# Last stage of a two-layer decoder: weights and decay table built earlier, another order of work per group

## The chip, the core and the metric

The kernel runs on one core of one Trainium2 chip. Its engines each have a queue of their own and run beside each other: TensorE (PE) multiplies matrices and transposes, VectorE (DVE), ScalarE (ACT) and GpSimd (POOL) work element by element, SyncE (SP) issues the transfers. They meet at semaphores alone. The metric is the time of one execution on the device in microseconds (us); the median of several executions counts.

## The reference

The input `x` has 32 sequences of 64 positions and 256 channels (2048 tokens). Six sublayers follow one another, each added to `x` and normalised over the channels. The change is in the last two and at the border to them:

```
x = _layernorm(x + _L1_attn_ref(x, ...))           # self-attention, 16 heads
x = _layernorm(x + _L1_xattn_ref(32, 64, 256, w, u, x, ctx_2048))
x = _layernorm(x + _L1_ffn_ref(x, wq_gate, s_gate, wq_up, s_up, wq_down, s_down))
...
def step(carry, kv_t):                             # _L1_xattn_ref, over the 64 positions
    p, q, o = carry
    no = jnp.maximum(o, u + kt)
    y = (exp(o - no) * p + exp(u + kt - no) * vt) / (exp(o - no) * q + exp(u + kt - no))
    no2 = jnp.maximum(w + o, kt)
    return ((exp(w + o - no2) * p + exp(kt - no2) * vt, exp(w + o - no2) * q + exp(kt - no2), no2), y)
...
W = (wq - 128.0) * scale                           # _L1_ffn_ref: integer weights, hidden width 704
out = (silu(x @ Wg.T) * (x @ Wu.T)) @ Wd.T
```

The first is called the mix here (a recurrence with a decay `w` and a bonus `u` per channel), the second the gated product with its down product.

## The kernel before

Each sublayer is a block of the program with its own queue order for each engine, written out by hand; the last block holds the mix and the gated product together (`wkv_and_ffn`). `X` lies in SBUF as 16 tiles of 128 tokens.

**Self-attention** (`self_attention`, tiles named `d_...`) runs slots: slot t starts tile t and carries the tiles before it through later steps, down to t - 5. The slots 16 to 20 start no new tile; they empty the pipeline. On DVE a slot's order is: `on` of tile t - 4 (L1482, L1483), row maxima and differences of t - 2 (L1489, L1494), `kB` of t - 1, `qkb` and its product of t, `sums` of t - 4 with its statistics (L1519, L80 to L94), and `X` of t - 5 (L108). Between `on` and `sums` of one tile lie POOL's `ob` (L1457), a transpose and the output product on PE.

**The last block** (tiles `e_...`) takes the tokens in five groups g of 4, 4, 4, 2 and 2 tiles, channels on the partitions in two halves c. The integer weights (`f_zq_in`, `f_zq_down`) were loaded long before. At its start DVE clears `o`, builds `wtab` (the decay `w` in each place, L1854 to L1858) and later `w_in` (gate and up weights less 128, L1943); POOL builds `w_down` (L1819, L1821). ACT takes nothing before `wtab` is there (`act.wait_ge(tabled, 1)`). For each group:

- PE's `front(g, c)` transposes `X` into `tp`, ACT's `keep_k` copies it out, DVE's `front` runs the scan of maxima (L1866) and two gaps, ACT's `exponentials` makes four factors from them, POOL's `times_v` multiplies by v, DVE's `back_scans`, `back_sums`, `back_divide`, `back_quotient` give y (L1878 to L1906).
- PE's `mixed_rows` transposes y, DVE's `mix(g)` adds it to `X` and takes statistics, POOL's `scales` raises them to the power -0.5 (L116), ACT's `apply_mix` writes `X`.
- PE's `transpose_x`, ACT's `keep_x` (L1771): the input `xT` of the gated product. In the turn of the next group: PE's `gate_up` for six slices ft of the hidden width (L1691, called gate product ft below), ACT's `gated` (silu, L1778), DVE's `product` (L1915), PE's `down` (L1703, for all tiles of a group), and a turn later DVE's `ffn` (sum and statistics), POOL's `scales`, ACT's `apply_ffn` (L1763).

Two PSUM buffers serve the gate products: gate product ft waits for `gated` of ft - 2, its up half for `product` of ft - 2. Nothing passes anything else in an engine's queue: the order of the code is the order of the work.

Of the kernel before, what the change touches and what calls it, by code (L numbers as in the profile page):

```python
# [1269 lines left out]
def self_attention(nc, shared, X, aps, operands):  # L1270
# [10 lines left out]
    with ctx:  # L1281
# [159 lines left out]
        def _(pool):  # L1441
# [4 lines left out]
            def slot(t, par):  # L1446
# [13 lines left out]
                if there(t):  # L1460
# [11 lines left out]
        def _(dve):  # L1472
# [96 lines left out]
def wkv_and_ffn(nc, shared, X, aps, operands, out):  # L1569
# [3 lines left out]
    with ctx:  # L1573
# [4 lines left out]
        q_in, sc_in, q_down, sc_down, wu = operands.dst  # L1578
        wtab = sb("wtab", [P, KT, WB, L])
# [71 lines left out]
        def _(pe):  # L1651
# [75 lines left out]
            down(G - 1)  # L1727

        @block.scalar
        def _(act):  # L1730
            nc.scalar.preload_act_table(ACT.Exp)
            act.wait_ge(consts, 3)
            act.wait_ge(tabled, 1)
# [8 lines left out]
            def exponentials(g, c):  # L1742
# [332 lines left out]
```

## Time and profile before

| | us |
|---|---|
| three runs: median (lowest to highest) | 1358.27 (1355.87 to 1358.32) |
| the profiled execution | 1355.37 |
| its span | 1353.8 |
| busy: PE, DVE, ACT, POOL | 1113.5, 915.1, 663.7, 544.8 |
| last block, from the start of its first instructions | 1133.5 to the end |

The times in the rows count from the start of the span. A row of the timeline is: start, duration, engine, line, operation, result and operands, shapes, how many instructions; in brackets how long the engine had been idle before it, and whose result ended that. "PEclk" is the clock granted to TensorE as a share of full speed: 1.00 is 2.4 GHz, 0.50 is 1.2 GHz.

### The profile page before, as it was taken

The page shows a single profiled execution, that of the slowest core. Times are in us where ns is not written, and L with a number is a line of the kernel's source. Part 1 is how long each engine was busy: PE and PEld are TensorE (multiplying, and loading weights), DVE is VectorE, ACT ScalarE, POOL GpSimd, SP SyncE. Part 2 cuts the span into 40 slices and gives each one's busy share as a digit, 9 for nine tenths or more (in the row PEclk, how much of TensorE's full clock was granted, in tenths as well). Part 3 has the DMA queues.
Part 4 walks back from the last instruction along what each step waited for, and adds up shares of the span by engine and source line. Part 5 has one row for each costly group of instructions (what it writes and reads, how often), then busy time and mean ns, then how long its engine had stood idle before and what let it go on. Part 6 is the DMA issues. An engine that isn't in the chain of part 4 may idle for free. (4 is left out here: it accounts for less than half of the span.)

```text
span 1353.8 us, 21493 instructions
## 1 busy us (share of the span) xinstructions
PE 1113.5 (82%) x6851; PEld 658.1 (49%) x6866; DVE 915.1 (68%) x1840; ACT 663.7 (49%) x1320; POOL 544.8 (40%) x512
## 2 busy tenths in 40 slices
PE   6999999999969999999984577764788883189986
PEld 2564563654644445444542355553365552035455
DVE  3436426335237999999996588994677776887671
ACT  3434425334327888888862355564244433444442
POOL 2313304314144545554530678873444543212110
PEclk9999999999969999999997799997899996589999
DMA  8000000000020000000003000000000000000000
GB/s 331 1 1 0 0 0 0 0 0 0 0 112 6 9 8 4 7 8 8 4 1 123 10 1 0 0 1 0 0 1 1 1 1 16 21 11 24 24 16 16
DMA packets 10613, 26.06 MB, mean 19 GB/s; under 512 B 1856, under 2 KB 5056, under 8 KB 9792
## 3 DMA queue, kind: packets, MB, share of 16 engines
q1 hardware_dynamic: 9984, 21.97, 4.5%
q10 hardware_dynamic: 576, 3.41, 0.6%
q8 instruction: 30, 0.49, 0.2%
q14 instruction: 23, 0.19, 0.0%
HBM read 23.28 MB, written 2.10 MB: 19 GB/s over the span
## 5 line engine op out<-in xcount | busy, mean ns | idle before, releaser
L824 DVE TENSOR_REDUCE b_nmax<-b_sp 128x2 f32<-128x512 f32 x256 | 168.8, 682 | 27.0 <-PE b_sp L593 26.2
L733 ACT ACTIVATE b_pt<-b_tp 128x512 f32<-128x512 f32 x256 | 139.1, 595 | 32.0 <-PE b_tp L605 31.7
L445 DVE TENSOR_TENSOR a_t<-a_proj,a_cosT 128x512 f32<-128x512 f32 x80 | 55.1, 689 | 115.5 <-ACT a_rot L381 115.3
L288 PE MATMUL a_proj<-a_xT,a_wq 128*128 x256 | 118.9, 602 | 0.0
L330 PE MATMUL a_accp<-a_wo,a_og 128*128 128x256 f32 x512 | 118.2, 384 | 0.0
L790 POOL TENSOR_TENSOR b_lo_part<-b_hi,b_xlo_rows 128x512 f32<-128x512 bf16 x64 | 67.3, 1051 | 106.7 <-ACT b_hi L718 106.7
L330 PEld LDWEIGHTS a_accp<-a_wo,a_og 128*128 128x128 f32 x512 | 95.3, 190 | 23.6 <-issue 12.0
L421 POOL TENSOR_TENSOR a_qr<-a_t 128x512 f32<-128x512 f32 x64 | 81.2, 1268 | 61.8 <-DVE a_t L446 61.8
L593 PE MATMUL b_sp<-b_qks 32*128 32x256 bf16 x512 | 85.1, 277 | 8.5 <-DVE b_nmax L824 7.3
L380 ACT COPY a_rot<-a_proj 64x512 f32<-64x512 f32 x80 | 46.6, 583 | 83.7 <-PE a_proj L288 81.5
L797 POOL TENSOR_TENSOR b_qks<-b_lo_part,b_xf 128x512 bf16<-128x512 f32 x64 | 82.0, 1281 | 13.3 <-POOL b_lo_part L790 10.5
L394 ACT COPY a_og<-a_op 128x256 f32<-128x256 f32 x128 | 38.4, 386 | 96.8 <-PE a_op L320 96.7
L288 PEld LDWEIGHTS a_proj<-a_xT,a_wq 128*128 128x128 f32 x256 | 46.7, 190 | 59.0 <-issue 57.4
L1169 POOL TENSOR_TENSOR c_h<-c_h 128x512 f32<-128x512 f32 x48 | 62.8, 1309 | 30.7 <-DVE c_h L1249 27.4
L446 DVE TENSOR_TENSOR a_t<-a_rot,a_sinT 128x512 f32<-128x512 f32 x80 | 73.7, 921 | 0.0
L643 PE MATMUL b_outp<-b_os,b_xgather 128*64 128x256 f32 x256 | 70.7, 400 | 2.5 <-ACT b_os L725 2.1
L629 PE MATMUL b_pvp<-b_pt,b_vs 128*32 128x256 f32 x1024 | 71.0, 396 | 1.8 <-ACT b_pt L733 1.8
L605 PE MATMUL b_tp<-b_qm,b_qks 32*128 32x256 bf16 x512 | 62.9, 274 | 0.8 <-ACT b_pt L733 0.7
L421 POOL TENSOR_TENSOR a_kr<-a_t 128x512 f32<-128x512 f32 x16 | 20.3, 1270 | 105.2 <-PE a_scp L308 57.9
L711 ACT ACTIVATE b_xf<-b_projp,b_xbias_qk 128x256 f32<-128x256 f32 x128 | 53.8, 471 | 17.2 <-PE b_projp L672 15.9
L1170 POOL TENSOR_TENSOR c_h<-c_h 128x512 f32<-128x512 f32 x48 | 61.8, 1287 | 0.0
L457 DVE TENSOR_TENSOR a_sc<-a_scp,a_decay 128x512 f32<-128x512 f32 x32 | 21.8, 681 | 54.4 <-PE a_scp L308 54.4
(245 smaller groups left out, 2500.1 us busy)
## 6 DMA issues: line engine op xcount, KB each, us to landing
a_wq<-in_wqT SPq DMA_DIRECT2D x4, 512.0 KB, 8.8
a_wo<-in_woT SPq DMA_DIRECT2D x1, 2048.0 KB, 13.8
X<-in_x SPq DMA_DIRECT2D x1, 2048.0 KB, 21.9
b_cs<-in_ctx SPq DMA_DIRECT2D x16, 128.0 KB, 2.1
a_xT<-in_xT SPq DMA_DIRECT2D x1, 1536.0 KB, 17.7
e_v<-in_ctxT SPq DMA_DIRECT2D x6, 256.0 KB, 2.8
out<-X SPq DMA_DIRECT2D x3, 512.0 KB, 4.2
f_zq_in<-in_zq_in SPq DMA_DIRECT2D x1, 1408.0 KB, 7.1
```

What stands on the lines that cost most here:

```text
L288: ins = nc.tensor.matmul(ps[:, :], w[:, kt, e0:e0 + DH], xT[:, kt, ds(i * ST_TOK, ST_TOK)], start=(kt == 0), stop=(kt == KT - 1))
L330: ins = nc.tensor.matmul(accp[t // 2][:, (t % 2) * D:(t % 2 + 1) * D], og[:, g % 2, hh, t * P:(t + 1) * P], wo[:, g * GROUP + hh, :], star ...
L421: nc.gpsimd.tensor_tensor(dst, t1[:, m % 2, :], t2[:, m % 2, :], ALU.add).then_inc(rope_done, 1)
L446: nc.vector.tensor_tensor(t2[:, m % 2, :], rot[:, m % 2, :], sinT[:, :], ALU.mult).then_inc(t_ready, 1)
L593: ins = nc.tensor.matmul(sp_[n % 2][:, qt * D:(qt + 1) * D], qks[r, j % 4, 0, qt * P:(qt + 1) * P], qks[r, j % 4, 1, :], start=True, stop= ...
L605: ins = nc.tensor.matmul(tp[hh % 2][:, kt * D:(kt + 1) * D], qks[r, (j - ago) % 4, 1, kt * P:(kt + 1) * P], qm[r, (j - ago) % 2, :], start ...
L629: ins = nc.tensor.matmul(pvp[STRIP * hh:STRIP * (hh + 1), 0:D], vs[:, (j - 2) // 4 % 2, kt, par * CH + half * HALF + hh, :], pt[:, j % 2, ...
L643: ins = nc.tensor.matmul(outp[S * par:S * (par + 1), k * D:(k + 1) * D], gather[:, half, k, :], os_[:, j % 2, :], start=(half == 0 and k = ...
L733: nc.scalar.activation(pt[:, j % 2, hh, :, :].rearrange("p k n -> p (k n)"), tp[hh % 2][:, :], ACT.Exp, scale=float(DC) ** -0.5).then_inc( ...
L790: nc.gpsimd.tensor_tensor(lo_part[:, j % 2, :, :], hi[:, j % 2, :, :], lo_rows[:, :].rearrange("p (k a) -> p k a", a=1).broadcast_to([P, 2 ...
L797: nc.gpsimd.tensor_tensor(qks[:, j % 4, :, :], lo_part[:, j % 2, :, :], xf[:, j % 2, :, :], ALU.add)\
L824: nc.vector.tensor_reduce(nmax[:, j % 2, n, :], sp_[n % 2][:, :].rearrange("p (q n) -> p q n", q=QT), AX.X, ALU.max, negate=True).then_inc ...
```

## The change

It does two things. `wtab`, `w_in` and `w_down` become tiles of an object `LateTables`, allocated before self-attention (`t_...`), and are built by DVE and POOL at the ends of self-attention's slots 16 to 20; `o` is no longer cleared in full. And the order inside a group's turn is another one on PE, ACT and DVE.

```
+class LateTables:
...
+    def on_vector(self, dve, t):
+        if t == TILES:
+            self.operands.wait(dve)
+            nc.vector.memset(self.wtab[:], 0.0).then_inc(self.tabled, 1)
+        if t == TILES + 1:
+            dve.wait_ge(self.tabled, 1)
+            for c in range(KT):
+                ins = nc.vector.tensor_scalar(self.wtab[:, c, :, :], self.wtab[:, c, :, :], wu[:, 0, c:c + 1], None, ALU.add)
+            ins.then_inc(self.tabled, 1)
+        if t in (TILES + 2, TILES + 3):
+            w = t - TILES - 2
+            nc.vector.tensor_scalar(self.w_in[:, w, :, :], q_in[:, w, :, :], ZERO_POINT, None, ALU.subtract).then_inc(self.w_ready, 1)
+        if t == TILES + 4:
+            dve.wait_ge(self.tabled, 2)
+            nc.vector.memset(self.wtab[:, :, :, 0:1], 2 * LOG_ZERO).then_inc(self.tabled, 1)
+    def on_pool(self, pool, t):
+        if t == TILES:
+            self.operands.wait(pool)
+            nc.gpsimd.tensor_scalar(self.w_down[:, :, :], q_down[:, :, :], ZERO_POINT, None, ALU.subtract).then_inc(self.wd_ready, 1)
+        if t == TILES + 1:
+            pool.wait_ge(self.wd_ready, 1)
+            nc.gpsimd.tensor_tensor(self.w_down[:, :, :], self.w_down[:, :, :], ...
...
@@ PE, the turn of group g
                 if g > 0:
-                    for ft in range(3, ZT - 1):
-                        gate_up(g - 1, ft)
+                    gate_up(g - 1, 3)
                 mixed_rows(g)
                 if g > 0:
-                    gate_up(g - 1, ZT - 1)
-                    down(g - 1)
+                    gate_up(g - 1, 4)
+                    gate_up(g - 1, 5)
+                    down(g - 1, 0)
                 transpose_x(g)
+                if g > 0 and tiles(g - 1) > 2:
+                    down(g - 1, 1)
...
@@ ACT, the turn of group g (cuts is the first half of exponentials before: two Relu)
                 if g > 0:
-                    for ft in range(3, ZT):
-                        gated(g - 1, ft)
+                    gated(g - 1, 3)
                 if g + 1 < G:
-                    nc.scalar.preload_act_table(ACT.Exp)
+                    cuts(g + 1, 0)
+                if g > 0:
+                    gated(g - 1, 4)
+                    gated(g - 1, 5)
+                if g + 1 < G:
+                    if g > 0:
+                        nc.scalar.preload_act_table(ACT.Exp)
                     exponentials(g + 1, 0)
                 apply_mix(g)
                 if g + 1 < G:
+                    cuts(g + 1, 1)
                     exponentials(g + 1, 1)
                 keep_x(g)
...
@@ DVE, the start of the last block
-            operands.wait(dve)
-            link(nc.vector.memset(o[:], 0.0))
-            for c in range(KT):
-                ins = nc.vector.tensor_scalar(wtab[:, c, :, :], o[:, c, :, :], wu[:, 0, c:c + 1], None, ALU.add)
-            link(ins)
-            nc.vector.memset(wtab[:, :, :, 0:1], 2 * LOG_ZERO).then_inc(tabled, 1)
-            dve.wait_ge(tabled, 1)
+            link(nc.vector.memset(o[:, :, :, 0:1], 0.0))
+            dve.wait_ge(tables.tabled, 3)
...
```

**DVE, the end of self-attention.** What stood from slot 17's `X` of tile 12 to the end of slot 18 before:

```order
L108 TENSOR_SCALAR X<-d_sums,d_mv 128x256
L1482 RECIPROCAL d_rden<-d_o_p 128x16
L1483 TENSOR_TENSOR d_on<-d_o_p,d_rden 128x256
L1519 TENSOR_TENSOR d_sums<-d_kT_p,d_xb 128x256
L80 BN_STATS d_stats<-d_sums 128x6
```

And now, with the same instructions some lines further down in the file:

```order
L108 TENSOR_SCALAR X<-d_sums,d_mv 128x256
L1593 TENSOR_SCALAR t_wtab<-t_wtab,f_wu 128x520 x2
L1483 RECIPROCAL d_rden<-d_o_p 128x16
L1484 TENSOR_TENSOR d_on<-d_o_p,d_rden 128x256
L1520 TENSOR_TENSOR d_sums<-d_kT_p,d_xb 128x256
```

The two adds stand between two steps of the pipeline that empties. In the same way the clearing of `t_wtab` stands behind slot 16's `X`, one `t_w_in` behind that of slot 18, the other behind slot 19's.

**PE, the turn of group 1, from gate product 3 on.** Before:

```order
L1691 MATMUL e_gp<-e_xT,e_w_in 128x512 x2
L1691 MATMUL e_up<-e_xT,e_w_in 128x512 x2
L1691 MATMUL e_gp<-e_xT,e_w_in 128x512 x2
L1691 MATMUL e_up<-e_xT,e_w_in 128x512 x2
L1667 MATMUL e_rows<-ident,e_y 128x128 x8
L1691 MATMUL e_gp<-e_xT,e_w_in 64x512 x2
L1691 MATMUL e_up<-e_xT,e_w_in 64x512 x2
L1703 MATMUL e_rows<-e_w_down,e_h 128x256 x24
L1679 MATMUL e_tp<-ident,X 128x128 x8
```

Now:

```order
L1736 MATMUL e_gp<-e_xT,t_w_in 128x512 x2
L1736 MATMUL e_up<-e_xT,t_w_in 128x512 x2
L1712 MATMUL e_rows<-ident,e_y 128x128 x8
L1736 MATMUL e_gp<-e_xT,t_w_in 128x512 x2
L1736 MATMUL e_up<-e_xT,t_w_in 128x512 x2
L1736 MATMUL e_gp<-e_xT,t_w_in 64x512 x2
L1736 MATMUL e_up<-e_xT,t_w_in 64x512 x2
L1748 MATMUL e_rows<-t_w_down,e_h 128x256 x12
L1724 MATMUL e_tp<-ident,X 128x128 x8
L1748 MATMUL e_rows<-t_w_down,e_h 128x256 x12
```

The transposes of y stand one gate product earlier, and those of `X` between the two halves of the down product.

**DVE, the turn of group 2** (`e_h` is `product` of group 1, `e_qp`, `e_acc`, `e_rden` and `e_y` belong to group 2). Before, behind `ffn(0)` and the first reciprocal:

```order
L1915 SCALAR_TENSOR_TENSOR e_h<-e_up,f_zsc_in,e_ag 128x512
L1906 TENSOR_TENSOR e_y<-e_acc,e_rden 128x512
L1878 SCALAR_TENSOR_TENSOR e_qp<-e_ex 128x520
L1881 SCALAR_TENSOR_TENSOR e_qp<-e_ex 128x520
L1915 SCALAR_TENSOR_TENSOR e_h<-e_up,f_zsc_in,e_ag 128x512
L1888 TENSOR_TENSOR e_acc<-e_ex,e_qp 128x512 x2
L1892 TENSOR_TENSOR e_acc<-e_acc,e_ex 128x512 x2
L1915 SCALAR_TENSOR_TENSOR e_h<-e_up,f_zsc_in,e_ag 128x512
L1898 RECIPROCAL e_rden<-e_acc 128x512
L1915 SCALAR_TENSOR_TENSOR e_h<-e_up,f_zsc_in,e_ag 128x512
L1906 TENSOR_TENSOR e_y<-e_acc,e_rden 128x512
```

Now, behind the first half's y and the whole of `finish_ffn(0)`:

```order
L1925 SCALAR_TENSOR_TENSOR e_qp<-e_ex 128x520
L1928 SCALAR_TENSOR_TENSOR e_qp<-e_ex 128x520
L1962 SCALAR_TENSOR_TENSOR e_h<-e_up,f_zsc_in,e_ag 128x512
L1935 TENSOR_TENSOR e_acc<-e_ex,e_qp 128x512 x2
L1939 TENSOR_TENSOR e_acc<-e_acc,e_ex 128x512 x2
L1962 SCALAR_TENSOR_TENSOR e_h<-e_up,f_zsc_in,e_ag 128x512
L1945 RECIPROCAL e_rden<-e_acc 128x512
L1962 SCALAR_TENSOR_TENSOR e_h<-e_up,f_zsc_in,e_ag 128x512
L1953 TENSOR_TENSOR e_y<-e_acc,e_rden 128x512
```

Before, four products stood ahead of y's second half; now three do. `product` 3, 4 and 5 follow later: 3 behind the next group's `front`, 4 between the sums and the statistics of the mix (`add_rows`, `measure`), 5 behind the statistics. The scans (L1878, L1881, shown as SCALAR_TENSOR_TENSOR here) now follow the statistics of `finish_ffn` at once.

## Rows read from the trace of the kernel before

**Rows 1.** Busy time by engine: start of the last block, turn of group 1.

```profile
1133.40:1186.80 53.40, 7.84 (x32) 6.27 (x32) 47.55 (x56) 23.55 (x28) 19.69 (x11) 0.50 0.09 25
1186.80:1231.70 44.90, 40.48 (x121) 21.53 (x121) 32.45 (x51) 18.87 (x25) 10.62 (x5) 0.89 0.02 6
```

The columns are: stretch, its length, busy us and instructions of PE, PE's weight loads, DVE, ACT and POOL, PEclk, the transfers' share and GB/s.

**Rows 2.** Timeline of DVE at the start of the last block.

```profile
1133.86 0.93 DVE L1854 MEMSET e_o<- 128x1040 f32 x1 [0.55 <-PEq L1281]
1134.82 6.90 DVE L1856 TENSOR_SCALAR e_wtab<-e_o,f_wu 128x520 f32<-128x520 f32 x2
...
1142.68 1.24 DVE L1866 TENSOR_TENSOR_SCAN e_o<-e_wtab,e_k 128x520 f32<-128x520 f32 x1 [0.80 <-ACT e_k L1740]
...
1147.88 1.69 DVE L1943 TENSOR_SCALAR e_w_in<-f_zq_in 128x1408 f32<-128x1408 int32 x2
1149.49 1.23 DVE L1878 TENSOR_TENSOR_SCAN e_qp<-e_ex 128x520 f32<-128x520 f32 x1
...
1153.88 3.21 DVE L1888 TENSOR_TENSOR e_acc<-e_ex,e_qp 128x512 f32<-128x512 f32 x2
```

**Rows 3.** Timeline of ACT at the start of the last block.

```profile
1133.57 1.28 ACT L1731 ACT_TABLE_LOAD   x1 [4.90 <-PEq L1281]
1141.95 1.07 ACT L1740 COPY e_k<-e_tp 128x512 f32<-128x512 f32 x2 [7.10 <-DVE e_wtab L1858]
...
1148.40 1.04 ACT L1751 ACTIVATE e_ex<-e_gap 128x1024 f32<-128x1024 f32 x1
```

**Rows 4.** Timeline of PE at the start of the last block.

```profile
1133.61 1.94 PE L1657 MATMUL e_tp<-ident,X 128*128 128x128 f32 x8 [2.81 <-PEq L1281]
```

**Rows 5.** Timeline of POOL at the start of the last block.

```profile
1133.79 4.09 POOL L1819 TENSOR_SCALAR e_w_down<-f_zq_down 128x1536 f32<-128x1536 int32 x1
1137.97 3.47 POOL L1821 TENSOR_TENSOR e_w_down<-e_w_down,f_zsc_down 128x1536 f32<-128x1536 f32 x1
```

**Rows 6.** Timeline of POOL, PE and DVE in self-attention's slot 18.

```profile
1120.18 0.72 POOL L1457 TENSOR_TENSOR d_ob<-d_on,d_sb_v 128x256 f32<-128x256 f32 x1 [5.02 <-DVE d_on L1483]
1120.96 0.44 PE L1343 MATMUL d_tr_p<-ident,d_ob 128*128 128x128 f32 x2 [1.71 <-POOL d_ob L1457]
1124.73 0.42 DVE L1519 TENSOR_TENSOR d_sums<-d_kT_p,d_xb 128x256 f32<-128x256 f32 x1 [4.63 <-PE d_kT_p L1379]
```

**Rows 7.** Timeline of PE: where it waits in the turns of the groups.

```profile
1215.89 13.61 PE L1703 MATMUL e_rows<-e_w_down,e_h 128*128 128x256 f32 x48 [3.21 <-DVE e_h L1915]
...
1231.68 1.98 PE L1691 MATMUL e_gp<-e_xT,e_w_in 128*128 128x512 f32 x4 [1.16 <-ACT e_xT L1771]
...
1256.14 11.97 PE L1703 MATMUL e_rows<-e_w_down,e_h 128*128 128x256 f32 x48 [2.13 <-issue]
...
1293.29 11.97 PE L1703 MATMUL e_rows<-e_w_down,e_h 128*128 128x256 f32 x48 [1.11 <-issue]
...
1306.58 1.13 PE L1691 MATMUL e_gp<-e_xT,e_w_in 128*128 128x256 f32 x4 [0.74 <-ACT e_xT L1771]
...
1312.07 1.13 PE L1691 MATMUL e_gp<-e_xT,e_w_in 128*128 128x256 f32 x4
```

**Rows 8.** Timeline of DVE in the turn of group 2.

```profile
1232.33 3.35 DVE L1898 RECIPROCAL e_rden<-e_acc 128x512 f32<-128x512 f32 x1
...
1246.90 0.68 DVE L1906 TENSOR_TENSOR e_y<-e_acc,e_rden 128x512 f32<-128x512 f32 x1
...
1253.30 1.40 DVE L80 BATCH_NORM_STATS2 e_wstats<-e_wsums 128x6 f32<-128x256 f32 x4
...
1255.30 0.74 DVE L1915 SCALAR_TENSOR_TENSOR e_h<-e_up,f_zsc_in,e_ag 64x512 f32<-64x512 f32 x1
```

**Rows 9.** Timeline of POOL: the power step beside DVE's scan, and away from it.

```profile
1177.21 1.90 POOL L116 TENSOR_TENSOR e_wmv<-e_wmv,neg_half 128x4 f32<-128x4 f32 x1 [21.28 <-DVE e_wmv L94]
...
1232.50 1.01 POOL L116 TENSOR_TENSOR e_fmv<-e_fmv,neg_half 128x4 f32<-128x4 f32 x1 [5.28 <-DVE e_fmv L94]
```

**Rows 10.** Timeline of ACT in the turn of group 4.

```profile
1309.59 2.07 ACT L1763 ACTIVATE X<-e_fsums,e_fshift,e_fmv 128x256 f32<-128x256 f32 x4 [1.27 <-POOL e_fshift L1836]
```

More of the change, by code:

```diff
@@ L1576, in wkv_and_ffn @@
         sem = lambda n: ctx.enter_context(nc.semaphore("e_" + n))
-        q_in, sc_in, q_down, sc_down, wu = operands.dst
-        wtab = sb("wtab", [P, KT, WB, L])
+        _, sc_in, _, _, wu = operands.dst
+        wtab, w_in, w_down = tables.wtab, tables.w_in, tables.w_down
         v = sb("v", [P, KT, WN])
@@ L1693, in gate_up, with down @@
                     ins.then_inc(s[full], 1)
-            def down(g):
-                pe.wait_ge(s["wd_ready"], 2)
+            def down(g, pair):
+                pe.wait_ge(tables.wd_ready, 2)
                 pe.wait_ge(s["h_ready"], (g + 1) * ZT)
-                for t in range(tiles(g)):
+                for t in (2 * pair, 2 * pair + 1):
                     use = row_use["ffn", g, t // 2]
@@ L1717, in _ @@
                 if g > 0:
-                    for ft in range(3, ZT - 1):
-                        gate_up(g - 1, ft)
+                    gate_up(g - 1, 3)
                 mixed_rows(g)
                 if g > 0:
-                    gate_up(g - 1, ZT - 1)
-                    down(g - 1)
+                    gate_up(g - 1, 4)
+                    gate_up(g - 1, 5)
+                    down(g - 1, 0)
                 transpose_x(g)
+                if g > 0 and tiles(g - 1) > 2:
+                    down(g - 1, 1)
             for ft in range(ZT):
                 gate_up(G - 1, ft)
-            down(G - 1)
+            for pair in range(tiles(G - 1) // 2):
+                down(G - 1, pair)
         @block.scalar
@@ L1740, in keep_k, with cuts @@
                 nc.scalar.copy(k[:, c, 0:seqs(g), 1:L], tp[c][:, 0:cols(g)].rearrange("p (b s) -> p b s", s=S)).then_inc(s["k_ready"], 1)
-            def exponentials(g, c):
+            def cuts(g, c):
                 n, b = num(g, c), slice(0, seqs(g))
@@ L1783, in _ @@
             for c in range(KT):
+                cuts(0, c)
                 exponentials(0, c)
@@ L1916, in product, with add_rows @@
                                                ag[0:r, ft % 2, 0:cols(g)], ALU.mult, ALU.mult).then_inc(s["h_ready"], 1)
-            def residual(kind, g, sums, stats, mv, shift, applied, var_ready):
+            def add_rows(kind, g, sums, applied):
                 n = tiles(g)
@@ L1930, in residual, with measure @@
                         ins.then_inc(s["rows_read"], 1)
+            def measure(kind, g, sums, stats, mv, shift, var_ready):
+                n = tiles(g)
                 dve.wait_ge(s["rows_read"], last_use(kind, g) + 1)
@@ L2019, in program @@
         zero = zero_point_operands(nc, ctx, aps)
+        late = LateTables(nc, ctx, zero)
         with ExitStack() as middle:
@@ L2023, in program @@
             hadamard_ffn(nc, shared, X, aps, ffn, (attn, zero))
-            self_attention(nc, shared, X, aps, attn)
-        wkv_and_ffn(nc, shared, X, aps, zero, out)
+            self_attention(nc, shared, X, aps, attn, late)
+        wkv_and_ffn(nc, shared, X, aps, zero, late, out)
 def _shape_tables():
```

78 lines of the change are left out of this document (45 added, 33 removed).

## The prediction

> **What bounds the kernel now.** I read the busy time by stretch first. In the 53.4 us from the start of the last block to the first gate product TensorE works for 7.84 and DVE for 47.55 [rows 1]: this stretch is one chain through DVE. In the turns of the groups it is the reverse: TensorE is busy for 40.48 of 44.90 us in the first [rows 1], so there only its waits can be won. Then I read each engine's timeline at the two places the change touches.
>
> At the start DVE's first scan runs at 1142.68, because ACT's copy of k starts at 1141.95 and waited 7.10 us for the decay table [rows 2, 3]. ACT's own table load ends at 1133.57 + 1.28 = 1134.85, and the transposes that the copy reads end at 1133.61 + 1.94 = 1135.55 for both halves [rows 3, 4]. The table is late because its two adds took 6.90 us. That is no size: 2 x 1408 elements take 1.69 us on the same engine with POOL at rest [rows 2], so 520 elements need some 0.3. They ran beside POOL's two passes over `w_down`; the second add ends at 1141.72, POOL's second pass at 1141.44, 0.28 earlier [rows 2, 5]. DVE was held until POOL was through.
>
> In the turns TensorE waits twice: ahead of the down product for the last `product` (3.21, 2.13 and 1.11 us) and ahead of the next gate product for ACT's copy of `xT` (1.16, later 0.74) [rows 7]. After the longest wait the down product took 13.61 us where its like takes 11.97 [rows 7], and the granted clock of that turn is 0.89 [rows 1]: part of it ran at 1.2 GHz.
>
> **The change, part by part.** *Start of the last block: -7.1 us.* With the table there, ACT copies k at 1134.9, when its load ends; the scan follows the copy's start by 0.73 as now (1142.68 - 1141.95), at 1135.6 instead of 1142.68 [rows 2, 3]. From there to the first gate product the order is the old one, so all of it moves by 7.1. Building `w_in` (1.69) gives nothing back here: the scan behind it waited for ACT's exponentials, which end at 1148.40 + 1.04 = 1149.44, and runs at 1149.49 [rows 2, 3].
>
> *End of self-attention: +3.2 us.* The slots that empty the pipeline are a ring: `on` of a tile on DVE, then POOL's `ob`, for which TensorE waits 1.71, then the output product, for which DVE's `sums` wait 4.63 [rows 6]; the statistics and the next tile's `on` follow on DVE. What is put behind a slot's last step delays the next `on`, and with it `ob`, the transpose, the output product and `sums`: it is paid in full although DVE is idle for half of the slot. Put there are the clearing of the table (0.93, from the clearing of the same number of elements), two adds (0.3 each, as above) and the two passes over `w_in` (1.69) [rows 2]: 0.93 + 0.6 + 1.7 = 3.2; the closing clearing of 16 columns is neglected. POOL's passes (4.09 and 3.47 [rows 5]) cost nothing: POOL waits 5.02 us for each `on` [rows 6]. Behind its first pass stand `xb` and `ob` of the next tile, behind the second `xb`; both passes start after the slot's power step and are done before the `on` or `sums` that asks for them. Bounds: +2.3 if the clearing found a gap, +9.5 if the adds meet POOL's second pass again (3.45 each). I take 3.2: the pass ends some 1.4 us before the adds start, by laying the moved steps into the old slot 17.
>
> Here the Trainium skill, "SBUF — State Buffer", section "Who interferes with whom", speaks against the move: it says that a `tensor_scalar` in a two-port mode and a GpSimd instruction lock each other out for a whole instruction. The 0.28 above agrees; by that rule one POOL instruction brought in between costs its rest, up to 3.47.
>
> *Down product and last `product`: -2.25, -1.2, -0.15 us in groups 1, 2, 3, and -1.65.* Now the statistics of the mix come ahead of the last `product`, and they can start only when the rows are there. With `mixed_rows` one gate product earlier, `product` 4 follows the fifth gate product at once (0.1 + 0.74) and the statistics take 1255.30 - 1253.30 = 2.0 [rows 8]; together 2.9, less than the 3.5 us of the sixth gate product (estimate: from 1231.68 to the end of the last one at 1256.14 - 2.13 = 1254.01 are 22.3 us for six of them and 1.3 of transposes [rows 7]). So `product` 5 starts when its gate product ends: 0.1 + 0.74 + 0.1 = 0.95 us of wait remain in place of 3.21, 2.13 and 1.11. A wait of 1.11 or 2.13 left the down product at 11.97, so after 0.95 it will be 11.97 in group 1 too, 1.65 less.
>
> This needs y in time. In group 2 y now needs from the first reciprocal (1232.33) to the second quotient (1247.58) 15.25 us [rows 8]; the first reciprocal, the first quotient and one `product` (3.35 + 0.68 + 0.74) leave that stretch, 10.5 remain. It starts when `finish_ffn` is through, 2.8 after the old down product ends (1232.33 - 1229.50 [rows 7, 8]), so y is there 13.3 us after the down product; four gate products and a transpose take 14.4. The margin is 1.1 us in group 2, more in 1 and 3.
>
> *Copy of `xT`: -1.16 and -1.16.* With the transposes between the halves of the down product, the copy has 6 us. It stands behind ACT's `apply_mix` and four more passes: some 2.07 + 4 x 1.04 [rows 3, 10] after the scales, done about 4 us before the second half ends.
>
> *Turn of group 4: +1.5 us.* Here the gate products are half as wide, and TensorE's fourth one waits, at 1312.07, for a `gated` behind `apply_ffn` of group 2 (1309.59 + 2.07) [rows 7, 10]. That chain starts when the down product of group 2 ends, at 1293.29 + 11.97 = 1305.26 [rows 7], 6.81 us earlier. The transposes now lie ahead of that end (1306.58 - 0.74 - 1305.26 = 0.6), so the chain starts 0.6 later, and the 0.74 that the copy took buys nothing. And DVE's scans now run straight behind the statistics, beside POOL's power step: that took 1.90 beside a scan, 1.01 away from one [rows 9]: +0.9. In groups 2 and 3 that delay falls into slack (wide gate products). Bounds 0.6 to 1.8.
>
> The Trainium skill, same page and section, says that a DVE instruction with two SBUF inputs contends with a GpSimd instruction that reads SBUF. By that rule POOL would stay out for both half-width scans, by estimate 1.23 together [rows 2], and the sum below would be 0.3 higher.
>
> *Sum:* -7.1 + 3.2 - 2.25 - 1.2 - 0.15 - 1.65 - 2.3 + 1.5 = -10.0, rounded, for an execution of 1355.37 (span 1353.8 and 1.6 around it): 1345.4. The three runs before lie 0.5 (lowest) to 2.9 (median) above that execution; I add 1.6 and predict a median of **1347**.
>
> **Rivals.** A change of this kernel can be told from none above 0.2%, 2.7 us; from there I call it faster or slower.
>
> *The tables cost what they free* (8%). The adds meet POOL's second pass: +6.3, 1353.3. For it: rows 2 and 5 show just this meeting. Against: 1.4 us of margin.
>
> *One collision per turn* (12%). DVE's multiplies were held beside POOL's product with v (3.21 for two [rows 2]); one such hold of up to 3 us in a turn makes y late by that less the slack: some 1.9 in group 2, 3 in group 4: 1351 to 1352.
>
> *Slower* (3%): `mixed_rows` one gate product earlier. It blocks TensorE's queue, so each microsecond by which y is late past the slack is one of TensorE, and the gate products 4 and 5 and all behind them wait. It decides from 10 + 2.7 us in four turns, over 3 a turn past the slack, two held pairs in each: 1361 or more. Against: DVE is idle for 12.4 of 44.9 us in the first turn [rows 1].
>
> *The groups give nothing* (7%): the waits reappear elsewhere in the turn, as I found for group 4. Then -7.1 + 3.2 = -3.9: 1353.
>
> *The tables are free* (5%): the ring has slack that I don't see. -3.2 more: 1344.
>
> **How the numbers follow.** The forecast has 65%. The half-clock stretches can shift by a microsecond or two in either direction when the steps move, which I can't price. The range takes in the free tables and the single collisions, and leaves out the collision of the tables, part of the empty groups and the slower case: 1343 to 1352.5. Faster (under 1355.6): 0.90; within 0.2%: 0.06, from the two weak cases; slower: 0.04.
>
> **What would show it.** In the profile after: the first scan about 2.1 us after the block's start; the adds at 0.3 each in slot 17; `on` of the later tiles later by 0.9, 1.5 and 2.4; no wait of TensorE ahead of the down product over 1 us, each half of it near 6.0; none at all ahead of the first gate product of groups 1 and 2; and in group 4 one ahead of the fourth gate product, longer than before. Wrong would be the sum if the adds took over 1 us, if TensorE waited at the transposes of y in groups 1 to 3, or if ACT's `gated` of 4, now behind `cuts`, held up the fifth `product`.

## The result, and the profile after

The changed kernel takes 1347.6 us (median of four runs, 1346.6 to 1348.46), the kernel before 1358.3 beside it: a ratio of 0.9905, 95% interval 0.9885 to 0.9926. 1347 was predicted.

The profiled execution took 1348.42 us, its span 1346.9, against 1355.37 and 1353.8. To see where the difference arises I cut each trace at the same events: slot 16's normalised rows on DVE (`X`, L108), PE's first transposes of the last block, gate product 0 of each turn, the end. "Ring" is the first of these stretches: the last slots of self-attention. All in us:

| kernel | ring | start | turn 1 | turn 2 | turn 3 | turn 4 | end | sum |
|---|---|---|---|---|---|---|---|---|
| before | 21.49 | 53.23 | 44.84 | 38.61 | 36.29 | 20.71 | 26.51 | 241.68 |
| after | 24.64 | 46.12 | 38.25 | 36.11 | 35.12 | 23.55 | 26.53 | 230.32 |
| difference | +3.15 | -7.11 | -6.59 | -2.50 | -1.17 | +2.84 | 0.0 | -11.36 |
| predicted | +3.2 | -7.1 | -5.06 | -2.36 | -0.15 | +1.5 | 0 | -10.0 |

The code ahead of slot 16's rows is the same in both but for GpSimd's first pass over `w_down`, which stands just ahead of them now and costs nothing there (7.15 us from slot 15's rows to slot 16's before, 7.16 after). Yet they stand at 1112.12 us before and at 1116.58 after, and in the twelve kernels below anywhere from 1109.67 to 1120.87. So that part differs between executions by up to 11 us, and the difference of two spans (6.9 here) says little. The stretches behind it mostly repeat within some hundredths, with three exceptions where the code is the same: the ring (21.49 before, 20.67 in e2), turn 1 (37.96 to 39.16) and turn 4 (22.54 to 23.55). The first two go with TensorE's clock, the third with a step of GpSimd, as e3 and e4 show. The stretches are what I compare; the ratios come from the timed runs.

The start and the turns, as windows (columns as under [rows 1]):

```profile
1141.10:1187.30 46.20, 7.81 (x32) 6.28 (x32) 38.21 (x51) 22.36 (x27) 12.19 (x9) 0.50 0.09 29
1187.30:1225.50 38.20, 37.20 (x120) 20.16 (x120) 34.81 (x45) 19.99 (x25) 9.29 (x5) 0.95 0.02 8
...
1296.80:1320.30 23.50, 18.58 (x81) 13.32 (x80) 11.70 (x36) 6.41 (x14) 3.70 (x4) 1.00 0.06 23
```

In turn 1 TensorE is now busy for 37.2 of 38.2 us, against 40.48 of 44.9 [rows 1]; in turn 4 it still stands idle for 4.9 of 23.5. DVE's timeline, from the ring to the first scan:

```profile
1124.82 0.88 DVE L1593 TENSOR_SCALAR t_wtab<-t_wtab,f_wu 128x520 f32<-128x520 f32 x2
...
1132.85 0.89 DVE L1597 TENSOR_SCALAR t_w_in<-f_zq_in 128x1408 f32<-128x1408 int32 x1
...
1139.49 0.89 DVE L1597 TENSOR_SCALAR t_w_in<-f_zq_in 128x1408 f32<-128x1408 int32 x1
...
1140.45 0.41 DVE L108 TENSOR_SCALAR X<-d_sums,d_mv 128x256 f32<-128x256 f32 x1
...
1143.19 1.24 DVE L1913 TENSOR_TENSOR_SCAN e_o<-t_wtab,e_k 128x520 f32<-128x520 f32 x1 [1.85 <-ACT e_k L1788]
```

The two adds that took 6.90 us [rows 2] take 0.88 here, and the first scan comes 1.97 us after the block's first transposes (1141.22). The last `X` of self-attention (1140.45) follows the second pass over `w_in` at once; in the kernel before DVE stood idle there, for GpSimd's power step:

```profile
1132.90 0.41 DVE L108 TENSOR_SCALAR X<-d_sums,d_mv 128x256 f32<-128x256 f32 x1 [0.44 <-POOL d_mv L116]
```

So about half of that pass filled a wait.

TensorE's timeline in turns 1, 2 and 4 (compare [rows 7]):

```profile
1187.34 3.78 PE L1736 MATMUL e_gp<-e_xT,t_w_in 128*128 128x512 f32 x4 [2.92 <-ACT e_xT L1822]
1190.92 1.93 PE L1736 MATMUL e_up<-e_xT,t_w_in 128*128 128x512 f32 x4
...
1212.87 6.00 PE L1748 MATMUL e_rows<-t_w_down,e_h 128*128 128x256 f32 x24 [0.95 <-issue]
1218.80 1.09 PE L1724 MATMUL e_tp<-ident,X 128*128 128x128 f32 x8
1219.73 5.93 PE L1748 MATMUL e_rows<-t_w_down,e_h 128*128 128x256 f32 x24
1225.59 1.98 PE L1736 MATMUL e_gp<-e_xT,t_w_in 128*128 128x512 f32 x4
...
1239.92 1.09 PE L1712 MATMUL e_rows<-ident,e_y 128*128 128x128 f32 x8
...
1248.98 6.00 PE L1748 MATMUL e_rows<-t_w_down,e_h 128*128 128x256 f32 x24 [0.95 <-issue]
...
1305.30 1.13 PE L1736 MATMUL e_gp<-e_xT,t_w_in 128*128 128x256 f32 x4 [2.73 <-ACT e_ag L1829]
...
1308.11 0.66 PE L1712 MATMUL e_rows<-ident,e_y 128*128 128x128 f32 x4 [0.82 <-DVE e_y L1953]
```

Ahead of the down product 0.95 us of wait are left, its halves take 6.00 and 5.93, and gate product 0 of turn 2 follows with no wait for the copy. The transposes of y in turn 2 (1239.92) come just in time: DVE's second quotient ends at 1239.87.

```profile
1239.19 0.68 DVE L1953 TENSOR_TENSOR e_y<-e_acc,e_rden 128x512 f32<-128x512 f32 x1
```

In turn 4 gate product 3 waits 2.73 us for a `gated` of ScalarE. What stands behind that wait, on DVE, POOL and ACT:

```profile
1299.72 0.69 DVE L1925 TENSOR_TENSOR_SCAN e_qp<-e_ex 128x260 f32<-128x260 f32 x1
...
1301.30 0.75 DVE L1935 TENSOR_TENSOR e_acc<-e_ex,e_qp 128x256 f32<-128x256 f32 x2
```

```profile
1299.89 1.32 POOL L116 TENSOR_TENSOR e_fmv<-e_fmv,neg_half 128x4 f32<-128x4 f32 x1 [9.39 <-DVE e_fmv L94]
1301.29 1.49 POOL L1888 TENSOR_TENSOR e_fshift<-e_fshift,e_fmv 128x4 f32<-128x4 f32 x1
```

```profile
1302.81 2.07 ACT L1814 ACTIVATE X<-e_fsums,e_fshift,e_fmv 128x256 f32<-128x256 f32 x4 [4.35 <-POOL e_fshift L1888]
1304.79 0.81 ACT L1829 ACTIVATE e_ag<-e_gp,f_zsc_in 128x256 f32<-128x256 f32 x2
```

POOL's two steps on four numbers per partition take 1.32 and 1.49 us, where before they took 1.01 and 0.20:

```profile
1308.26 1.01 POOL L116 TENSOR_TENSOR e_fmv<-e_fmv,neg_half 128x4 f32<-128x4 f32 x1 [8.96 <-DVE e_fmv L94]
1309.35 0.20 POOL L1836 TENSOR_TENSOR e_fshift<-e_fshift,e_fmv 128x4 f32<-128x4 f32 x1
```

`apply_ffn` waits for them, and the next two `gated` stand behind it.

### The profile page after: what moved, and what is told of

It is laid out like the page before. It is cut to its first block and busy times, and to the rows that moved or that the text cites. A ratio compares the mean times of both kernels' runs of the same rounds, so it can differ in the third digit from the quotient of the medians.

```text
span 1346.9 us, 21512 instructions
## 1 busy us (share of the span) xinstructions
PE 1114.7 (83%) x6866; PEld 657.0 (49%) x6866; DVE 911.2 (68%) x1841; ACT 661.9 (49%) x1319; POOL 545.4 (40%) x512
## 5 line engine op out<-in xcount | busy, mean ns | idle before, releaser
L797 POOL TENSOR_TENSOR b_qks<-b_lo_part,b_xf 128x512 bf16<-128x512 f32 x64 | 81.9, 1280 | 13.3 <-POOL b_lo_part L790 10.5
```

Source lines behind the costliest of these rows:

```text
L797: nc.gpsimd.tensor_tensor(qks[:, j % 4, :, :], lo_part[:, j % 2, :, :], xf[:, j % 2, :, :], ALU.add)\
```

## The experiments

The account that they test: the two halves of the change are separate, each stage gives what its own chain gives, and turn 4 loses through POOL's steps and `apply_ffn`. Each kernel has its own theory A and rivals, named ahead of its result. Every ratio is against the kernel before, on the same chip. The stages:

| kernel | ring | start | turn 1 | turn 2 | turn 3 | turn 4 | end | sum |
|---|---|---|---|---|---|---|---|---|
| e1 tables only | 24.89 | 46.14 | 43.07 | 40.30 | 36.28 | 20.71 | 26.53 | 237.92 |
| e2 order only | 20.67 | 53.30 | 38.44 | 36.13 | 35.47 | 23.54 | 26.50 | 234.05 |
| e3 ring free | 21.61 | 46.14 | 39.16 | 36.11 | 35.12 | 23.19 | 26.54 | 227.87 |
| e4 down whole | 25.15 | 46.13 | 39.51 | 37.43 | 36.12 | 21.15 | 26.54 | 232.03 |
| e5 apply late | 24.90 | 46.16 | 37.96 | 36.13 | 35.12 | 20.90 | 24.50 | 225.67 |
| e6 half first | 24.90 | 46.13 | 37.96 | 36.12 | 35.12 | 20.91 | 26.55 | 227.69 |
| e7 warm | 24.82 | 46.13 | 36.44 | 36.13 | 35.11 | 22.54 | 26.49 | 227.66 |
| e8 passes late | 28.06 | 46.12 | 38.10 | 36.11 | 35.12 | 23.54 | 26.55 | 233.60 |
| e9 | 21.39 | 46.15 | 36.43 | 36.11 | 35.12 | 19.21 | 24.51 | 218.92 |
| e10 | 21.38 | 44.09 | 38.02 | 36.10 | 35.12 | 19.21 | 24.51 | 218.43 |
| e11 | 18.99 | 44.46 | 37.64 | 36.11 | 35.11 | 19.21 | 24.58 | 216.10 |
| e12 | 18.98 | 46.15 | 36.44 | 36.12 | 35.11 | 19.21 | 24.52 | 216.53 |

**e1, the tables alone:** `LateTables` as in the change, the order of the groups as before.

> The tables are built in the self-attention's last slots as in the changed kernel; the last block keeps the old order of products, residuals and transposes. Theory A (the two halves of the change are separate and add up): the start of the last block gives -7.1 us, the ring of slots takes +3.2, sum -3.9, ratio to the kernel before about 0.997; the turns of groups 1 to 4 stay within half a microsecond of the old ones (44.8, 38.6, 36.3, 20.7 from gate product 0 to the next). Rival B (the ring pays whatever it was given): the sum is 0 and the ratio 1.000. Rival C (the surplus in group 1's turn came from the tables, by a TensorE that starts earlier after its pause): the turn of group 1 falls by 1 to 1.5 us here too, sum about -5.2.

Ratio 0.9969 (0.9954 to 0.9984), -4.2 us; 3.9 was expected. Start and ring are those of the changed kernel. Turn 1 fell by 1.8 (C said 1 to 1.5), but turn 2 rose by 1.7, which no theory had. TensorE's timeline:

```profile
1189.31 3.50 PE L1736 MATMUL e_gp<-e_xT,t_w_in 128*128 128x512 f32 x4 [2.92 <-ACT e_xT L1816]
1192.64 1.88 PE L1736 MATMUL e_up<-e_xT,t_w_in 128*128 128x512 f32 x4
...
1216.79 13.40 PE L1748 MATMUL e_rows<-t_w_down,e_h 128*128 128x256 f32 x48 [3.21 <-DVE e_h L1949]
...
1256.84 13.65 PE L1748 MATMUL e_rows<-t_w_down,e_h 128*128 128x256 f32 x48 [2.13 <-issue]
```

The waits are those of [rows 7] to the hundredth. The lengths are not: the up half of gate product 0 takes 1.88 (3.20 before), and the down product behind the wait of 2.13 takes 13.65 (11.97 before). The order is the old one, so these 1.8 and 1.7 us are TensorE's clock, not the order; the windows of the second down product, of e1 and then of the kernel before, show it in the granted clock, 0.88 against 1.00:

```profile
1257.00:1271.00 14.00, 14.00 (x53) 9.88 (x53) 5.96 (x13) 4.61 (x9) 3.40 (x4) 0.88 0.00 0
```

```profile
1256.20:1268.20 12.00, 12.00 (x49) 8.52 (x50) 5.65 (x12) 4.72 (x9) 3.52 (x4) 1.00 0.00 0
```

**e2, the order alone:** the tables built in the last block as before.

> The tables are built at the start of the last block as before, the block has the new order of products, residuals, cuts and transposes. Theory A (additive): groups 1 to 3 give the 10.3 us that the changed kernel's profile shows there (6.6, 2.5, 1.2), group 4 takes 2.8 back, so -7.4, ratio about 0.9945; the start of the last block stays at 53.3 us from its first instruction to gate product 0. By the prediction's own terms it would be -6.1 (ratio 0.9955). Rival C (1.3 us of group 1's gain hang on the tables, through the clock): -6.1 and a gate product 0 whose up half still takes 3.2 us.

Ratio 0.9933 (0.9915 to 0.9952). The four turns give 6.87 (-6.40, -2.48, -0.82, +2.83), so theory A holds. Turn 1 has its surplus with the tables in their old place: C falls. With e1 the sums make -3.76 - 7.63 = -11.39, the whole change -11.36. That they meet to 0.03 is partly luck: e2's ring is 0.82 shorter than before with the same code in it, and turn 1 alone doesn't add up (-1.77 in e1, -6.40 in e2, -6.59 in the change).

**e3, DVE builds nothing in the ring:**

```
+        if t == TILES + 2:                      # GpSimd
+            nc.gpsimd.memset(self.wtab[:], 0.0).then_inc(self.tabled, 1)
...
+        if t == TILES + 4:                      # ScalarE
+                ins = nc.scalar.activation(self.wtab[:, c, :, :], self.wtab[:, c, :, :], ACT.Identity, bias=wu[:, 0, c:c + 1])
...
+            for w in range(2):                  # VectorE, last block, behind front(0, c)
+                tables.on_vector(dve, TILES + 2 + w)
```

> VectorE builds nothing in the self-attention's last slots: GpSimd clears the decay table after its two passes over the down weights and sets its first column at the end, ScalarE adds the decays after its last slot's work, and VectorE builds the gate and up weights in the last block after its first two scans, beside the exponentials. Theory A (in the ring, a microsecond on VectorE is a microsecond of the block): slot 16 to the block's start gets shorter by 3.1 us against the changed kernel, less up to 0.9 if the two additions on ScalarE now end last; the start of the last block stays at 46.2 us to gate product 0; ratio to the kernel before about 0.988 to 0.9885. Rival B (half of the 3.15 us was GpSimd's passes, which delay its additions, or TensorE's clock): 1.5 us or less comes back, ratio about 0.9895. Rival C (the weights on VectorE in the last block are not covered): 3.4 us of it is lost again there, ratio 0.991.

Ratio 0.9876 (0.9858 to 0.9894). The ring gives back 3.03 of 3.15 us, and the start stays at 46.14 though DVE builds `w_in` in it: A. POOL's two passes are still in the self-attention's last slots here and show no cost: from slot 16's rows to slot 17's, where the second pass runs, are 6.95 us, as before. What POOL's clearing and ScalarE's adds cost is not told apart from the clock (a ring without any tables took 21.49 before and 20.67 in e2). The clock also takes 0.91 back in turn 1, whose code is that of the changed kernel: 39.16, with 2.85 us for the up half of gate product 0.

In turn 4 POOL's shift takes 0.48 here, not 1.49, though code and start against DVE's product are the same. Turn 4 falls by 0.36 alone, because gate product 3 then runs partly at the half clock (1.82 us, 1.13 in the changed kernel). POOL and DVE there:

```profile
1293.34 0.48 POOL L1891 TENSOR_TENSOR e_fshift<-e_fshift,e_fmv 128x4 f32<-128x4 f32 x1
```

```profile
1293.35 0.75 DVE L1939 TENSOR_TENSOR e_acc<-e_ex,e_qp 128x256 f32<-128x256 f32 x2
```

**e4, the down product whole:** the loop over its pairs runs ahead of `transpose_x`.

> The changed kernel, but the down product of a group runs whole before the transposes of the next, as in the kernel before. Theory A (the copy of the transposed tile is hidden by the second half of the down product): the gate product waits again for the copy, +1.16 us in each of the turns of groups 1 and 2 and as much or less in group 3, together +2.3 to +3.5; ratio to the kernel before about 0.9925. Rival B (TensorE's pause for the copy buys nothing or the clock takes it back): within 0.5 us of the changed kernel, ratio 0.9905.

Ratio 0.992 (0.9903 to 0.9937). Turns 1 to 3 lose 1.26, 1.32 and 1.00, as A says, but turn 4 gains 2.40. POOL there:

```profile
1297.10 0.48 POOL L1887 TENSOR_TENSOR e_fshift<-e_fshift,e_fmv 128x4 f32<-128x4 f32 x1
```

1.0 of the 2.4 is POOL's shift: 0.48 here, 1.49 in the changed kernel. That is no effect of the edit: of the seven kernels with these steps in this order the shift takes 1.48 to 1.49 in four (the changed kernel, e2, e5, e8) and 0.48 in three (e3, e4, e7). The start doesn't tell them apart: it lies 0.01 us ahead of DVE's first product in the changed kernel and in e3, and in the same hundredth in e2 and e4. What decides stays open. The remaining 1.4 is order: gate product 0 of turn 4 comes 1.32 after the end of the down product (1294.01 against 1292.69), in the changed kernel 0.07 ahead of it, and the chain to `apply_ffn` starts from that end. So at group 3 the split gains 1.00 in turn 3 and gives 1.4 back in turn 4, the 1.0 of the shift left aside.

**e5, `apply_ffn` late** and **e6, the second half first.** e5 puts it behind `gated` 2 in turn 4, and behind the last `gated` at the end; e6 edits DVE's turn 4:

```
+                if last:                        # g == G - 1
+                    back_scans(g, 1)
+                    back_sums(g, 1)
+                    back_divide(g, 1)
+                    back_quotient(g, 1)
                 if g > 1:
                     finish_ffn(g - 2)
```

> The changed kernel, but in the turn of group 4 ScalarE applies the norm of group 2's rows after the gated products 1 and 2 instead of ahead of them, and after the last group's gated products instead of behind its first. Theory A (TensorE's 2.73 us wait in group 4's turn is the gated product 1 standing on ScalarE behind that norm, which waits for GpSimd): the wait goes, TensorE then waits about 1 us for the quotient, and the turn falls from 23.55 to about 21.1 us; at the end the wait of 1.71 us ahead of gate product 3 goes too, 26.5 to about 24.8. Together -4.1 against the changed kernel, ratio to the kernel before about 0.9875. Rival B (the next wait in line, VectorE's products, takes most of it): -1 or less in each place, ratio 0.989 or more.

> The changed kernel, but in the turn of group 4 VectorE does the whole second channel half of the mixing (scans, sums, reciprocal, quotient) ahead of the residual of group 2's rows, in its idle time of 4.7 us there, instead of behind it. Theory A (GpSimd's small power step and shift, 1.32 and 1.49 us, are held by VectorE's scans and sums that follow it at once): without them the two take about 0.7 to 0.9 and 0.2 us, the norm is applied some 1.7 to 2 us earlier, the wait of 2.73 us ahead of gate product 3 falls to about 0.8 and the wait of 0.82 us for the quotient goes: -2.5 to -2.9, ratio to the kernel before about 0.9885. Rival B (the small steps are slow by themselves and the scans do not matter): 1.4 us or less comes back, from the quotient and from scans that no longer stand in the chain, ratio about 0.9895.

Ratios 0.9873 (0.9852 to 0.9895) and 0.9882 (0.9857 to 0.9906). e5 takes 2.65 from turn 4 and 2.03 from the end; TensorE's timeline has the wait of 1.16 that A left for the quotient:

```profile
1295.58 1.03 PE L1736 MATMUL e_gp<-e_xT,t_w_in 128*128 128x256 f32 x4
...
1298.64 0.66 PE L1712 MATMUL e_rows<-ident,e_y 128*128 128x128 f32 x4 [1.16 <-DVE e_y L1954]
```

POOL's steps stay at 1.32 and 1.48 there, but `gated` 1 and 2 no longer stand behind them. e6 takes 2.64. Its POOL:

```profile
1303.02 1.01 POOL L116 TENSOR_TENSOR e_fmv<-e_fmv,neg_half 128x4 f32<-128x4 f32 x1 [9.39 <-DVE e_fmv L94]
1304.10 0.20 POOL L1888 TENSOR_TENSOR e_fshift<-e_fshift,e_fmv 128x4 f32<-128x4 f32 x1
```

With no scan or sum behind the statistics the two steps have their old 1.01 and 0.20: it was DVE that held them, and rival B (slow by themselves) falls. Of the wait ahead of gate product 3 there remain 1.43 us, not the 0.8 that A left; the one for y is gone.

**e7, TensorE kept busy** ahead of gate product 0 by matmuls that add nothing to the result:

```
+                    nc.tensor.matmul(gp[1][:, :], shared["ident"][:, :], X[:, 4:6, :].rearrange("p t d -> p (t d)"), start=True, stop=True)
```

> The changed kernel with 4 more matmuls of 128x512 on TensorE ahead of the first transposes of the last block's gate product (in its 8.84 us of idle time there) and 2 more behind them (in its 2.92 us); they write a bank that nobody reads before it is written anew. Theory A (gate product 0 runs at the half clock because TensorE has stood idle ahead of it): gate product 0 takes 1.9 us instead of 3.78 and the transposes ahead of it 1.3 instead of 1.97, -2.0 to -2.6 in the start of the last block and in group 1's turn together, ratio to the kernel before about 0.989. Rival B (the added matmuls run at the half clock themselves, or the clock falls again over the pause): no gain, and up to 0.9 us lost where the last two reach beyond the pause, ratio 0.9905 to 0.991.

Ratio 0.9889 (0.9869 to 0.9909). TensorE's timeline:

```profile
1173.34 5.39 PE L1755 MATMUL e_gp<-X,ident 128*128 128x512 f32 x8
1182.40 1.09 PE L1724 MATMUL e_tp<-ident,X 128*128 128x128 f32 x8 [3.66 <-ACT X L1815]
1183.33 3.17 PE L1755 MATMUL e_gp<-X,ident 128*128 128x512 f32 x4
1187.29 1.98 PE L1736 MATMUL e_gp<-e_xT,t_w_in 128*128 128x512 f32 x4 [0.78 <-ACT e_xT L1830]
```

Its windows, with PEclk in the third column from the right:

```profile
1173.30:1178.70 5.40, 5.40 (x10) 2.06 (x8) 5.29 (x18) 4.01 (x4) 1.03 (x1) 0.66 0.00 0
1178.70:1182.40 3.70, 0.04 (x1) 0.00 (x1) 2.59 (x4) 2.13 (x5) 3.62 (x3) 1.00 0.01 2
...
1183.30:1186.50 3.20, 3.20 (x6) 0.87 (x4) 3.17 (x5) 3.17 (x4) 0.14 (x2) 0.58 0.24 87
```

The added matmuls begin at the half clock and end at the full one; it holds over the pause and the transposes, falls during the second pair, and is up again at gate product 0. Gate product 0 takes 1.98 (3.78) and the transposes 1.09 (1.97): A is right on the clock, and turn 1 falls by 1.81, a little under its 2.0 to 2.6. The start gains nothing from the faster transposes: the copy that ends it stands on ScalarE behind four other passes. Turn 4's -1.0 is POOL's shift (0.48) again, not the edit.

**e8, POOL's passes late:** both in slot 17, so that the second meets DVE's adds.

> The changed kernel with both GpSimd passes over the down weights in slot 17, so that VectorE's two additions into the decay table stand beside the second pass instead of behind it. Theory A (the additions cannot run while GpSimd goes over its table): they take the rest of the pass, about 3 us in place of 0.88, the ring from slot 16 to the block's start grows from 24.6 to about 27, ratio to the kernel before about 0.992. Rival B (the 7.10 us at the old block's start had another cause, such as the additions' own first-time cost): 0.88 us again, no change, ratio 0.9905.

Ratio 0.9927 (0.9911 to 0.9942). The ring grows by 3.2 (against e5 and e6) to 3.4 (against the changed kernel). What was held:

```profile
1126.13 3.43 POOL L1610 TENSOR_TENSOR t_w_down<-t_w_down,f_zsc_down 128x1536 f32<-128x1536 f32 x1
```

```profile
1126.51 3.20 DVE L108 TENSOR_SCALAR X<-d_sums,d_mv 128x256 f32<-128x256 f32 x1
...
1129.63 1.35 DVE L1593 TENSOR_SCALAR t_wtab<-t_wtab,f_wu 128x520 f32<-128x520 f32 x2
```

Not the adds themselves, as I had expected, but the norm's `tensor_scalar` ahead of them, 3.20 us instead of 0.40; it ends at 1129.71, POOL's pass at 1129.56. The mechanism is that of the old block start, and B falls. The two adds themselves are held again in e2, which has them beside POOL's passes as before:

```profile
1135.93 6.90 DVE L1909 TENSOR_SCALAR t_wtab<-e_o,f_wu 128x520 f32<-128x520 f32 x2
```

So the engines don't meet at semaphores alone: the norm waits for no semaphore of that pass. "Whoever issues first gets the shared pair for the whole instruction", says the Trainium skill, "SBUF — State Buffer", section "Who interferes with whom", of a GpSimd instruction and a `tensor_scalar` in a two-port mode; the 0.15 us between the two ends agree.

**e9 to e12, together.** e9 is e3, e5, e6 and e7 on the changed kernel; e10 adds an earlier copy, with one added matmul in place of two behind the transposes; e11 adds matmuls in the ring as well; e12 is e9 with those in the ring, without the earlier copy.

```
+                    if g == 0:                  # e10, e11: behind cuts(1, 1)
+                        keep_x(g)
...
+                if TILES + 2 <= t <= TILES + 3: # e11, e12: ahead of ob's transposes
+                    for _ in range(2):
+                        nc.tensor.matmul(qk_p[:, :], shared["ident"][:, :], w_qk[:, 0, :], start=True, stop=True)
```

> Four of the single edits together on the changed kernel: VectorE's ring free of the tables, the norm of group 2 applied late and group 4's second channel half first, and the added matmuls ahead of gate product 0. Theory A (each edit removes a different wait, so they add up): the ring gives 3.0 us, group 1's turn 1.8 to 2.2, group 4's turn 3.8 (both edits there free the same wait, together they also free the 1.2 and 1.4 us that each left), the end 2.0; together -10.6 to -11 against the changed kernel, ratio to the kernel before about 0.9825. Rival B (a wait that these edits free in group 4 is taken over by VectorE's or GpSimd's next step): group 4's turn stays at 20.9, ratio 0.9835.

> The same with one edit more: at the end of group 0, ScalarE copies the transposed rows for the gate product ahead of the four exponentials of group 1's second half (behind its cuts) instead of behind them, and one added matmul stands in the shorter pause in place of two. Theory A (gate product 0 waits for ScalarE's two exponentials, 2.1 us, not for the transposes): the start of the last block falls from 46.1 to about 44.2 us, ratio 0.981. Rival B (the exponentials come later by the same time and hold VectorE's scans and the first gated product): the 1.9 us come back in group 1's turn, ratio 0.9825.

> The same with two added matmuls of 128x512 on TensorE in each of the self-attention's last two slots with rows to transpose, in the idle time of 2.1 to 2.5 us ahead of those transposes; they write a bank that is read no more. Theory A (the last slots run at the half clock because TensorE has idled there): the transposes of the exponentials, the two products behind them and the last projection take about 1.0 us each instead of 1.8 to 1.9, the ring gets shorter by 1.5 to 2.5 us, ratio 0.9795. Rival B (in the ring without the tables the clock is full anyway until its last slot, and the added matmuls hold the transposes): no gain or 0.5 us lost, ratio 0.981 to 0.9815.

> The four edits together with the added matmuls in the ring, and ScalarE's copy left behind the exponentials where the changed kernel has it. Theory A (edits on different waits add up): from slot 16's normalized rows to the end 218.9 less 2.4 us, 216.5, ratio to the kernel before about 0.980. Rival B (what the ring gives is lost at the block's start, because TensorE's clock falls again there before the first transposes): 218.5 or more, ratio 0.982.

Ratios: e9 0.9819 (0.9793 to 0.9845), e10 0.9836 (0.9809 to 0.9862), e11 0.982 (0.9794 to 0.9846), e12 0.9795 (0.9778 to 0.9813). e9's edits add up: -11.40 by the stages, 10.6 to 11 expected; turn 4 gives 4.34, more than either edit alone. Against e9, e10's start falls by 2.06 and turn 1 gives 1.59 back, rival B. TensorE in turn 1, in e10 and then in e11:

```profile
1182.54 2.92 PE L1739 MATMUL e_gp<-e_xT,t_w_in 128*128 128x512 f32 x4 [0.43 <-ACT e_xT L1833]
...
1198.77 1.09 PE L1715 MATMUL e_rows<-ident,e_y 128*128 128x128 f32 x8 [0.42 <-DVE e_y L1969]
```

```profile
1176.05 2.14 PE L1743 MATMUL e_gp<-e_xT,t_w_in 128*128 128x512 f32 x4
...
1191.91 1.09 PE L1719 MATMUL e_rows<-ident,e_y 128*128 128x128 f32 x8 [0.83 <-DVE e_y L1973]
```

With the one added matmul gate product 0 is partly at the half clock in e10 (2.92 against 1.98 in e9), and TensorE now waits for DVE's y. The clock isn't what takes the gain: in e11 gate product 0 takes 2.14, the wait for y is 0.83 instead, and start and turn 1 together are 0.5 shorter than in e9 in both. e11 and e12 take 2.4 from the ring. TensorE in slot 18 (from the transposes of the exponentials on), in e10, which has no added matmuls there, and in e11:

```profile
1126.17 1.65 PE L1365 MATMUL d_s_p<-ident,d_ex 128*128 128x128 f32 x8
1127.62 1.92 PE L1379 MATMUL d_kT_p<-d_sw_o,d_oT 128*128 128x256 f32 x4
```

```profile
1121.71 1.04 PE L1369 MATMUL d_s_p<-ident,d_ex 128*128 128x128 f32 x8
1122.58 1.03 PE L1383 MATMUL d_kT_p<-d_sw_o,d_oT 128*128 128x256 f32 x4
```

By the stages e11 is 25.58 us shorter than the kernel before, e12 25.15 and the change itself 11.36. Which of e9, e11 and e12 is the fastest the timed runs don't say: their intervals overlap, and e11's 2.8 us against e9 by the stages don't show in its ratio.

## Why the prediction was right

- **Start of the last block, -7.1:** measured -7.11, in e1 -7.09. The reading of [rows 2, 5], that DVE's adds were held by POOL's passes, is shown by e8, where the same pass holds another `tensor_scalar`.
- **Ring, +3.2:** measured +3.15; 24.6 to 25.2 in six kernels with the tables there, 20.7 to 21.6 in the five without them and without added matmuls. Shown by e3. That it meets to 0.05 is partly luck: the two groups spread by 0.5 and 0.9 with the clock, and two parts were off in opposite directions. The adds take 0.44 each, not 0.3, and `w_in` 1.78, so 3.59 us were put there, not 3.2; but it is not "paid in full". By the distance of one slot's `X` from the next, the clearing costs 0.96, the adds and the first pass over `w_in` 1.70 together, and the second pass, 0.89 long, only 0.43: DVE stood idle there before, waiting 0.44 for POOL. The rival "the tables cost what they free" needed POOL's pass to reach the adds; pushed there by e8 it costs 3.2 to 3.4, not the 6.3 that I priced.
- **Down product and last `product`:** the remaining wait of 0.95 came to the hundredth, the halves as priced. But one premise was weak: that a wait of 1.11 or 2.13 leaves the down product at full clock. In e1 a wait of 2.13 was followed by 13.65 us. The conclusion held: behind 0.95 this did not happen in any profile with the new order, and turn 2 took 36.1 in each with the split. The margin for y was luck in group 2: 1.1 us were priced, 0.05 were left. y was there 14.2 us after the down product (1239.87 against 1225.66), not 13.3.
- **Copy of `xT`, -1.16 twice:** e4 puts it at 1.26 and 1.32.
- **Turn 1, -5.06 predicted, -6.59 measured:** the surplus is mostly the up half of gate product 0, 1.93 instead of 3.20. It comes and goes with the clock (e1 has it with the old order), which the prediction named and left unpriced.
- **Turn 4, +1.5 predicted (0.6 to 1.8), +2.84 measured:** the mis-sized step. The mechanism was right (transposes ahead of the end of the down product, POOL held by DVE's scans, `apply_ffn` ahead of `gated`), and e5 and e6 show it from both sides. TensorE's gate product 3 comes 2.99 later after gate product 0 (1.39 of order, 1.60 of POOL), and 0.15 come back behind it. Two sizes were off. POOL's hold is not 0.9 but 1.60: the power step 0.31 longer, and the shift behind it, which I left out, 1.29. Of the shift's hold 1.0 comes and goes between kernels with the same steps (e4); where it was short, in e7, turn 4 rose by 1.83. And I gave turn 3 only its 0.15: the 0.74 of the copy and part of the 0.6 of transposes are gained in turn 3 and given back in turn 4. Over both turns +1.35 was predicted, +1.67 measured.
- **Sum:** -10.0 predicted, -11.36 measured; turn 1's surplus of 1.5 is mostly the clock, and turns 3 and 4 were off by -1.0 and +1.3. The median lies 0.6 us from the predicted 1347; that is closer than the sum could promise, since executions differ by up to 11 us ahead of the ring alone. No rival occurred: TensorE never waited at the transposes of y in turns 1 to 3.

Why the early stages differ by up to 11 us between executions of the same code stays open. Since the ring's and turn 1's clock also varies between kernels with the same code there (turn 1: 37.96 to 39.16 in six), a difference of less than a microsecond in these two, by itself, proves little.

## What to carry to other kernels

Work moved into a pipeline that empties is paid on any engine that is part of its loop, however idle that engine is on the whole, except where it fills that engine's own wait for another (0.46 of 0.89 us in one place here); put it on one that the loop doesn't wait for. Small steps on GpSimd cost what the VectorE instructions issued beside them let through, so look at what follows the statistics, not at the step's own size. When a wait is taken from TensorE, look at what its clock did in the stage: a few matmuls that compute nothing bought 1.8 us in one stage and 2.4 in another here.

## What the hardware showed that I had not expected

- A GpSimd step of four numbers took 1.48 to 1.49 us beside VectorE's products in four kernels and 0.48 in three, with the same steps around it and starts that agree to 0.01 us: a microsecond of turn 4 that none of these edits controls, and whose cause stays open.
- TensorE's clock after the same wait of 2.13 us was full in one execution and partly half in another (11.97 and 13.65 us).
- The granted clock can lag behind what TensorE does: in e7 it was 1.00 in a pause of 3.7 us and 0.58 in the 3.2 us of matmuls right behind it.
